# Batched one-hots in the histogram, and GpSimd's gather and scatter passes written out, in a four-layer graph network

## The edit

The histogram counts one end of the edges after the other; one `scalar_tensor_tensor` makes the one-hots of 7 tiles, all 392 payload gathers stand beside it, and the widening of `x` moves there from the weights. In the edge passes GpSimd's loops become straight code that reads the index columns directly; ScalarE's index copies, their ring buffers and semaphores go.

```diff
-            @repeat(dve, TILES // SLOTS)
-            def _(i):
-                for u in range(SLOTS):
-                    wait(dve, used, i * SLOTS + u + 3 - SLOTS)
-                    for k in range(2):
-                        nc.vector.tensor_scalar(oh[:, u, k, 0:BLK], t.iota[:, 0:BLK],
-                                                lo[:, k, bass.ds(i * SLOTS + u, 1)], None, ALU.is_equal)
-                        last = nc.vector.tensor_scalar(oh[:, u, k, BLK:], t.iota[:],
-                                                       hi[:, k, bass.ds(i * SLOTS + u, 1)], None, ALU.is_equal)
-                    last.then_inc(ready, 1)
+            for k in range(2):
+                @repeat(dve, TURN)
+                def _(i):
+                    for u in range(2):
+                        at = bass.ds((i * 2 + u) * B, B)
+                        wait(dve, used[k][u], i)
+                        for digit, low, high in ((lo, 0, BLK), (hi, BLK, BLK + NBLK)):
+                            wide_as = [P, B, high - low]
+                            ins = nc.vector.scalar_tensor_tensor(oh[:, u, :, low:high], t.iota[:, 0:high - low].unsqueeze(1).to_broadcast(wide_as),
+                                                                 0.0, digit[:, k, at].unsqueeze(2).to_broadcast(wide_as), ALU.add, ALU.is_equal)
+                        ins.then_inc(ready[k][u], 1)
...
         @block.gpsimd
         def _(pool):
-            payload_rows(nc, t, t.raw, 0, range(EARLY), t.got_s)
+            payload_rows(nc, t, t.raw, 0, range(TILES), t.got_s)
+            pool.wait_ge(t.got_s, 16 * TILES)
...
+        @block.scalar
+        def _(act):
+            act.wait_ge(ends_in, 16)
+            for m in range(XC):
...
+                nc.scalar.copy(wide[:, m % 2, :, 0:D], narrow[:, m % 2]).then_inc(x_wide, 1)
...
```

In `edge_pass` (the score pass and `round_pass` are changed alike):

```diff
-            def gather(i, u):
-                pool.wait_ge(idx_ready[u], i + 1)
+            def gather(n):
+
+                i, u = n // RING, n % RING
...
-                pool.sem_inc(pool_passed, 1)
                 for c in range(CT):
-                    at = bass.IndirectOffsetOnAxis(gidx[:, u, c:c + 1], 0)
+                    at = bass.IndirectOffsetOnAxis(idx[:, n * CT + c:n * CT + c + 1], 0)
...
-                @staged(pool, ROUNDS, RING, lag)
-                def _(ago):
-                    for i, u in ago(0):
-                        gather(i, u)
-                    if nodes:
-                        for i, u in ago(lag):
-                            scatter(i, u)
+                for n in range(ROUNDS * RING + lag):
+                    if n < ROUNDS * RING:
+                        gather(n)
+                    if nodes and n >= lag:
+                        scatter(n - lag)
...
-                    if table is not None:
-                        act.wait_ge(gathered[u], (i + 1) * 16 * CT)
-                        nc.scalar.copy(gidx[:, u], idx[:, bass.ds((order(i + 1, u)) * CT, CT)]).then_inc(idx_ready[u], 1)
```

More of the change, by code:

```diff
@@ L171, in digits, with histogram @@
     link(dve.tensor_copy(hi, tmp))
-def histogram(nc, t, lo, hi):
+def histogram(nc, t, x, lo, hi):
+    B, TURN = CT, TILES // (2 * CT)
     with ExitStack() as ctx:
@@ L182, in sem @@
             return ctx.enter_context(semaphore(nc, name))
-        SLOTS = 4
-        oh = sb("onehots", [P, SLOTS, 2, BLK + NBLK], F16)
+        oh = sb("onehots", [P, 2, B, BLK + NBLK], F16)
         zeros = sb("hist_zeros", [P, NBLK], F16)
@@ L191, in histogram, with part @@
         ps = ctx.enter_context(nc.psum_tensor("hist_ps", [P, 8, 512], F32))
[L192 to L197, removed]
+        XC = 16
+        narrow, wide = sb("x_narrow", [P, 2, J // XC, D]), sb("x_wide", [P, 2, J // XC, D + 1])
+        ends = sb("x_ends", [P, J])
+        ready, used = ([[sem(f"{n}{k}{u}") for u in range(2)] for k in range(2)] for n in ("onehots_ready", "onehots_used"))
+        zero, begun, chain, pe, stored = (sem(n) for n in ("hist_zero", "hist_begun", "hist_chain", "hist_pe", "hist_stored"))
+        x_in, x_out = ([sem(f"{n}{u}") for u in range(2)] for n in ("x_in", "x_out"))
+        x_wide, ends_in = sem("x_wide"), sem("x_ends_in")
         block = ctx.enter_context(nc.Block())
+        def part(table, m):
+            return table.rearrange("(p j) w -> p j w", p=P)[:, m * (J // XC):(m + 1) * (J // XC), :]
         @block.gpsimd
         def _(pool):
-            payload_rows(nc, t, t.raw, 0, range(EARLY), t.got_s)
+            payload_rows(nc, t, t.raw, 0, range(TILES), t.got_s)
+            pool.wait_ge(t.got_s, 16 * TILES)
         @block.vector
@@ L206, in _ @@
             nc.vector.memset(zeros[:], 0.0).then_inc(zero, 1)
-            @repeat(dve, TILES // SLOTS)
-            def _(i):
-                for u in range(SLOTS):
-                    wait(dve, used, i * SLOTS + u + 3 - SLOTS)
-                    for k in range(2):
-                        nc.vector.tensor_scalar(oh[:, u, k, 0:BLK], t.iota[:, 0:BLK],
-                                                lo[:, k, bass.ds(i * SLOTS + u, 1)], None, ALU.is_equal)
-                        last = nc.vector.tensor_scalar(oh[:, u, k, BLK:], t.iota[:],
-                                                       hi[:, k, bass.ds(i * SLOTS + u, 1)], None, ALU.is_equal)
-                    last.then_inc(ready, 1)
-            dve.wait_ge(used, TILES + 2)
             c = Chain(dve, chain)
             for k in range(2):
+                @repeat(dve, TURN)
[8 more added lines that the diff above has]
+                        ins.then_inc(ready[k][u], 1)
+                for u in range(2):
+                    dve.wait_ge(used[k][u], TURN)
                 c.link(nc.vector.tensor_copy(cnt[:, k, :, :], ps[:, 2 * k:2 * k + 2, 0:NBLK]))
-            for k in range(2):
-                dve.wait_ge(pe, 2 * k + 1)
+                first = 6 * k
+                dve.wait_ge(pe, first + 1)
                 c.link(nc.vector.tensor_tensor_scan(incl[:], t.ones[:, 0:1].to_broadcast([P, NBLK]), ps[:, 5, 0:NBLK],
@@ L225, in _ @@
                 c.link(nc.vector.tensor_tensor(t.base_hi[:, k, :], incl[:], ps[:, 5, 0:NBLK], ALU.subtract))
-                dve.wait_ge(pe, 2 * k + 2)
+                dve.wait_ge(pe, first + 2)
                 for m in range(2):
@@ L234, in _ @@
                     c.link(nc.vector.tensor_scalar(node[:, k, m, :], node[:, k, m, :], NONE, None, ALU.add))
[L235 to L238, removed]
+                for a in range(k + 1):
+                    for g in range(4):
+                        dve.wait_ge(pe, first + 2 + 4 * a + g + 1)
+                        c.link(nc.vector.tensor_copy(t.turned[:, k + a, g, :], ps[0:Q, 4 + g, 0:BLK]))
         @block.tensor
@@ L247, in _ @@
                                            start=True, stop=False, skip_group_check=True)
[L248 to L257, removed]
-            for k in range(2):
-                pe_.wait_ge(chain, [2, 4][k])
+            for k in range(2):
+                @repeat(pe_, TURN)
+                def _(i):
+                    for u in range(2):
+                        pe_.wait_ge(ready[k][u], i + 1)
+                        for n in range(B):
+                            for m in range(2):
+                                ins = nc.tensor.matmul(ps[:, 2 * k + m, 0:NBLK], oh[:, u, n, m * P:(m + 1) * P],
+                                                       oh[:, u, n, BLK:], start=False, stop=False, skip_group_check=True)
+                        ins.then_inc(used[k][u], 1)
+                done = 17 * k
+                pe_.wait_ge(chain, done + 1)
                 for m in range(2):
@@ L266, in _ @@
                 nc.tensor.matmul(ps[:, 7, 0:NBLK], t.beforef[:], cnt[:, k, 1, :], start=False, stop=True).then_inc(pe, 1)
[L267 to L273, removed]
+                for a, source in enumerate((node[:, 0],) if k == 0 else (cnt[:, 1], node[:, 1])):
+                    for g in range(4):
+                        pe_.wait_ge(chain, done + 13 + (4 * (a - 1) + g + 1 if a else 0))
+                        for m in range(2):
+                            ins = nc.tensor.transpose(ps[0:Q, 4 + g, m * P:(m + 1) * P],
+                                                      source[:, m, g * Q:(g + 1) * Q], t.ident[:])
+                        ins.then_inc(pe, 1)
@@ new lines, in _ @@
+        @block.scalar
+        def _(act):
+            act.wait_ge(ends_in, 16)
+            for m in range(XC):
+                act.wait_ge(x_in[m % 2], 16 * (m // 2 + 1))
+                if m >= 2:
+                    act.wait_ge(x_out[m % 2], 16 * (m // 2))
+                nc.scalar.copy(wide[:, m % 2, :, D], ends[:, m * (J // XC):(m + 1) * (J // XC)])
+                nc.scalar.copy(wide[:, m % 2, :, 0:D], narrow[:, m % 2]).then_inc(x_wide, 1)
+                act.wait_ge(x_wide, m + 1)
+                act.dma_start(part(t.xe, m), wide[:, m % 2]).then_inc(x_out[m % 2], 16)
+            for u in range(2):
+                act.wait_ge(x_out[u], 16 * XC // 2)
```

(144 more changed lines are left out.)

8 lines of the change are left out of this document (removed).

## What the kernel has to compute

```python
x = _layernorm(x + _L0_gnn_ref(x, ..., edge_index, edge_type_200))  # attention per edge, 5 propagation hops, 4 heads
x = _layernorm(x + _L1_gnn_ref(x, edge_index, W, b, gamma, beta, 4))  # 4 rounds of normalised sums over edges
x = _layernorm(x + _L2_gnn_ref(x, edge_index, edge_weight, W, bias))  # Chebyshev, K=3: two propagations
x = _layernorm(x + _L3_gnn_ref(x, edge_index, ...))  # relu(linear(x))[src] summed by dst, batch norm
```

```python
msgs = A[:, :, None] * Z[tail_ids]
Z_new = jax.ops.segment_sum(msgs, head_ids, num_segments=N_ENTITIES) + ALPHA * Z0
```

## Where the time went without the edit

| | |
|---|---|
| median of 3 runs | 12527.61 us (12525.27 to 12553.72) |
| profiled execution | 12530.44 us, span 12528.4 us |
| GpSimd (POOL) busy | 7970.6 us, 64%, 7868 instructions |
| VectorE (DVE) busy | 6192.3 us, 49% |
| TensorE (PE) busy | 5224.8 us, 42%, mean granted clock 0.634 |
| ScalarE (ACT) busy | 2525.6 us, 20% |
| code-fetching DMA queues q8 and q14 | 35 and 86 packets, 0.57 and 0.70 MB |

### Its profile

The page is one execution under the profiler, slowest core; times in us unless marked ns, Lnnn a source line. Parts: engine busy times, 40 slices in busy tenths (PEclk is TensorE's granted clock), DMA queues, the critical chain, the costliest instruction groups (busy, mean ns, idle before and its releaser), DMA issues. The chain is left out here.

```text
span 12528.4 us, 106638 instructions
## 1 busy us (share of the span) xinstructions
PE 5224.8 (42%) x22423; PEld 3562.3 (28%) x22423; DVE 6192.3 (49%) x12511; ACT 2525.6 (20%) x5103; POOL 7970.6 (64%) x7868
## 2 busy tenths in 40 slices
PE   2908994000000344455566778533301223722255
PEld 1302221000000344454444556322201222522234
DVE  8921115777878544475555779533233222521126
ACT  0012221022222222222223333111000000300044
POOL 1747774776767777727676756577677776077710
PEclk9958996555555555577677777655555555755576
DMA  4042222444545211286555656322132222711167
GB/s 176 3 176 57 58 58 74 155 148 150 165 150 165 68 41 42 89 275 162 154 169 164 203 172 194 98 57 60 48 78 59 35 35 56 213 27 23 23 239 259
DMA packets 1006915, 1433.80 MB, mean 114 GB/s; under 512 B 591793, under 2 KB 692965, under 8 KB 996426
## 3 DMA queue, kind: packets, MB, share of 16 engines
q1 hardware_dynamic: 703032, 1057.66, 26.4%
q0 software_dynamic: 277408, 257.07, 10.6%
q10 hardware_dynamic: 26354, 117.78, 2.3%
HBM read 851.10 MB, written 715.31 MB: 125 GB/s over the span
## 5 line engine op out<-in xcount | busy, mean ns | idle before, releaser
L2508 POOL DMA_INDIRECT r_got<-state,r_gather_idx x1176 | 1191.1, 1013 | 487.6 <-issue 353.8
L292 POOL DMA_INDIRECT payload_or_bias_rows<-payload,place x784 | 900.5, 1149 | 666.9 <-ACTq L177 260.1
L1343 POOL DMA_INDIRECT hop_got<-edges_b,hop_gather_idx x784 | 788.6, 1006 | 272.3 <-issue 238.5
L1343 POOL DMA_INDIRECT hop_got<-edges_a,hop_gather_idx x784 | 782.1, 998 | 266.3 <-issue 255.5
L1594 PE MATMUL hop_ps_into<-hop_out,span_s 128*128 128x256 f32 (+1 forms) x10 | 5.6, 661 | 2045.1 <-DVE hop_out L1478 2044.3
L1346 POOL DMA_INDIRECT gin_got<-x,gin_gather_idx x392 | 373.9, 954 | 504.1 <-ACT gin_runs_now L1520 384.9
L1478 DVE SCALAR_TENSOR_TENSOR hop_out<-hop_out,hop_runs_now,hop_ps_msg 128x256 f32<-128x256 f32 x1176 | 565.6, 481 | 52.6 <-DVE hop_ps_msg L1431 2.9
L1594 PEld LDWEIGHTS hop_ps_into<-hop_out,span_s 128*128 128x128 f32 x10 | 2.5, 312 | 2047.5 <-DVE hop_out L1478 2046.5
L1354 POOL DMA_INDIRECT sum<-hop_out,hop_put_idx x392 | 430.4, 1098 | 119.5 <-issue 119.5
L2517 POOL DMA_INDIRECT x<-r_yt,r_put_idx x392 | 403.6, 1030 | 144.1 <-issue 114.2
L2646 DVE TENSOR_REDUCE r_stat<-r_sq 128x14 f32<-128x896 f32 x196 | 212.0, 1081 | 558.3 <-ACT r_sq L2825 558.0
(11 more groups left out here) (709 smaller groups left out, 16897.2 us busy)
## 6 DMA issues: line engine op xcount, KB each, us to landing
edges_a<-hop_out SPq DMA_DIRECT2D x112, 896.0 KB
edges_b<-hop_out SPq DMA_DIRECT2D x112, 896.0 KB, 4.3
hop_side<-x_dst SPq DMA_DIRECT2D x280, 224.0 KB, 4.4
r_in<-state SPq DMA_DIRECT2D x112, 448.0 KB, 4.8
r_own<-state SPq DMA_DIRECT2D x84, 448.0 KB, 4.5
g_rows<-r_gx SPq DMA_DIRECT2D x84, 448.0 KB, 2.9
own<-first_y SPq DMA_DIRECT2D x56, 462.0 KB
xt<-first_second SPq DMA_DIRECT2D x56, 462.0 KB, 4.8
```

What stands on the lines that cost most here:

```text
L292: nc.gpsimd.indirect_dma_start(out=rows[:, n, :], out_offset=None, in_=t.pay, in_offset=bass.IndirectOffsetOnAxis(t.place[:, k, n:n + 1], ...
L1343: pool.indirect_dma_start(out=got[:, u, c, :], out_offset=None, in_=table, in_offset=at, bounds_check=EP - 1, oob_is_err=False).then_inc(g ...
L2508: pool.indirect_dma_start(out=got[:, n, c, :], out_offset=None, in_=table, in_offset=bass.IndirectOffsetOnAxis(gidx[:, n, c:c + 1], 0)).th ...
```

## Forecast, written ahead of the run

GpSimd was taken to bound the kernel nearly everywhere the change acts. The sum was 12,528 - 107 (index-copy waits) + 170 (code fetches) - 3 (histogram and weights), about 12,590 us, range 12,420 to 12,700.

## Timing with the edit

The kernel now needs 1.4% more time.

The changed kernel is slower: 12729.52 us median (12719.19 to 12735.66, 6 runs) against 12549.65 us (12525.27 to 12570.27, 6 runs) of the kernel before, ratio 1.0145, 95% interval 1.0132 to 1.0158. The profiled execution has a span of 12734.5 us, 206 us more than before.

A forecast was written before the change was run, and what follows sets the result against it.

The forecast's parts named there:

- a cost of written-out code: Passes written out: code run once must be fetched, 24 ns per transfer over about 7,050 transfers, +170 us.
- the histogram and the weights come out about even: Histogram to end of weights: 909 us after against 912 before, entered in the sum as -3 us.
- The one-hots' own time: Histogram: 112 pairs at 1.13 ns per element cost an estimated 576 us, against 339 us before.
- ScalarE's widening of `x`: Moved from the weights to under the histogram, where it pays for the slower one-hots; no separate size given.
- The gathers' time: Histogram before the change: 392 payload gathers at 1.149 us plus the 0.33 gap, ending near 841 us.
- the index copies cost GpSimd 133.8 us in the rounds, of which 107 come back: Round passes: 133.8 us in 31 waits for ScalarE's index copies, 80% of it counted as gain, -107 us.
- the issue gap of 0.30 us is the same in loops and in straight code: Indirect transfers: a gap of about 0.30 us follows each, looped or written out, so writing out removes none.
- The strongest case for the other side, 12,380 us: Whole kernel: fetches hidden, ScalarE waits vanish whole, gathers at 1.0 us beside new one-hots; faster was given 0.34.

## Review

### Why the prediction was wrong, though its sign was right

The kernel became slower, as forecast, but by 1.45% (12729.52 us against 12549.65), and for another reason than the one given. It was forecast at 12,590 us with a range up to 12,700. That the sign came out was luck: a cost of written-out code that isn't there stood where the loss in the histogram should have been.

**The main cause of the measured outcome.** The new one-hot instructions read two tensors from SBUF, the iota and the digits, and while they run GpSimd's payload gathers are held off. A gather of 0.94 us took 1.64 or 2.62 us, one to each VectorE instruction of 2.02 or 3.01 us; 159 of the 392 were left over when the one-hots ended. The histogram ends only with its last gather, and the weights and the score pass come behind it, so the score pass began 211 us later (943 to 1154 us). With the iota read from PSUM, the same instructions equally long, nearly all gathers beside them took 0.94 to 0.95 us and the kernel 12556.74 us, 1.001 times the time before (0.9998 to 1.0022); its score pass began at 971 us, so 184 of the 211 us are the held-off gathers'. With the iota as float32 but in SBUF it took 12746.2 us. So it is the second SBUF operand, not the length of the instruction or the width of the operand; nor is it the iota, since in the kernel before a gather took 1.30 us beside a `tensor_tensor` of two other SBUF tensors and 0.94 beside one of PSUM and SBUF.

The Trainium skill, on the page SBUF — State Buffer, section "SBUF: two separate sides", says that VectorE and GpSimd share a pair of SBUF ports as an exclusive lock, and that a VectorE instruction with two SBUF inputs takes it against a GpSimd operation that reads SBUF. By that rule the PSUM operand frees the gathers, and the trace agrees (2.62 us to 0.94). The same section of the Trainium skill says that the lock is held for the whole instruction. The long instructions agree with it: each gather ended 0.90 us after the next VectorE instruction had begun. Cut into instructions of one tile, a row of them kept single gathers out for 155 and 173 us, so there the measurement goes beyond the page.

**The step that failed: that the histogram and the weights come out about even.** It set 909 us for the end of the weights against 912 in the kernel before, and it had to price three things: the one-hots, the widening of `x`, the gathers. The one-hots' own time was sized well: 576 us forecast, 560 us measured from first to last start. ScalarE's widening of `x` went under them as said: ScalarE was done with it by about 680 us, while the one-hots ran until 826. The gathers' time was not even a term after the change: unsaid, they were taken to be done when the one-hots were. They ended at 1025.7 us, and the weights at 1106.7. For the kernel before, the step put 392 gathers at the group's mean of 1.149 us and a gap of 0.33. That mean was used as a property of the gather; it was one of the gather and of what VectorE did at the time, and it covers 784 gathers, half of them in later passes. The histogram's own ended at 824.7 us, not 841, and the weights at 895.7, not 912. So even with the gathers set free the step was 27 us off, not even (922.7 us with the iota in PSUM). The profile before did show what mattered: in its own timeline the gathers took 1.02 us in one stretch of the one-hots and 1.41 in another, and 0.94 behind them. That spread was the clue, and it was not priced.

**That written-out code costs 24 ns a transfer, +170 us, was wrong.** It rested on rare gaps among the payload gathers. In the written-out passes no gap behind a hop or Chebyshev gather is over 0.3 us. With the passes written out and the histogram as before, the kernel took 12527.55 us against 12536.36, ratio 0.9994 (0.998 to 1.0007). The gaps of the payload gathers remain (258.0 us over 781, up to 5.7 us); in the histogram the long ones, about 3 us, stand behind every 113 gathers in a row. Their cause was not tried.

**That the index copies cost GpSimd 133.8 us in the rounds, of which 107 come back, was wrong in the second half.** The copies and their waits did go. But 94.6 us of waits for VectorE's running sums took their place: GpSimd was up against the next limit, the buffers that VectorE had yet to free. With their idle time the rounds' gathers took 1678.7 us before and 1667.7 after, 11 us less in place of 107. What follows the start of the score pass took 5 us less in all.

**That the issue gap of 0.30 us is the same in loops and in straight code held:** 238.9 us over 784 scatters before, 238.8 after.

So a forecast of slower came from a cost that doesn't exist, and the cost that does was in a stage that the sum had at zero. The strongest case for the other side, 12,380 us, assumed gathers of 1.0 us beside the new one-hots, and that all 133.8 us of waits come back (the terms given for it make about 12,391). The gathers' pace was the thing to test: with the operand in PSUM it comes true, and the kernel still only ties with the one before, since the one-hots themselves then end the stage and the waits in the rounds don't come back.

### What to carry to other kernels

Before work is put beside VectorE on GpSimd, look at how many tensor operands the VectorE instruction reads from SBUF. An indirect transfer beside such a two-operand instruction took 1.7 to 2.8 times its time here (1.64 and 2.62 us against 0.94), and a mean measured beside other instructions doesn't carry over; a copy of the small operand in PSUM was enough to set it free. When a wait is taken away from the engine that bounds a pass, ask which wait stands right behind it: here 94.6 of 133.8 us came back under another name.

### What the runs showed of the hardware

- The one-hots on VectorE don't pay in this contention: their pairs are 4.86 us apart beside held-off gathers and 4.85 beside free ones (403.82 to 408.68 us in the changed kernel, 398.95 to 403.80 with the operand in PSUM). That isn't shown for every instruction: in the kernel before, a `tensor_scalar` of the histogram (`node_flags`) took 0.36 us at its shortest and 0.62 beside a gather; no run was made on that.
- Shorter instructions don't cure it. One-hots of one tile, 0.42 and 0.56 us each, let gathers through at 1.03 to 1.20 us for a while and then none for 155 and for 173 us, until VectorE paused.
- Beside the old one-hots, with one tensor operand in SBUF, 16 bits wide, the gathers were slower too, more mildly (1.02 and 1.41 us against 0.94). No run was made on that, and its cause is open.
